# Inverse deviations of two groups by a power on GpSimd, and three searches ahead of the first row maxima

## What was changed

GpSimd gets a constant of -0.5. Ahead of the first tile of the third and of the fourth group that it normalises it raises the group's variance plus epsilon to the power -0.5, in one instruction of 128x24. ScalarE's two roots and VectorE's two `take_rstd` of these groups go. The statistics of tiles 40 to 63 are taken without a break, and the third search (`part_max(2)`) moves from a place between the row maxima to the place ahead of them.

```diff
+POWER_GROUPS = (2, 3)
...
-LARGEST_OF = {(-2, 4): 2, (-2, 7): 3, (0, 1): 4, (0, 3): 5, (0, 5): 6, (1, 0): 7}
+LARGEST_OF = {(-2, 7): 3, (0, 1): 4, (0, 3): 5, (0, 5): 6, (1, 0): 7}
...
+        minus_half = small[:, 9:10]
...
+            g.memset(minus_half, -0.5)
...
+            def take_power(group):
+
+                tiles = STATS_OF[group]
+                pool.wait_ge(variance_ready, group + 1)
+                pool.wait_ge(mean_ready, group + 1)
+                g.tensor_tensor(rstd[:, tiles], spread[:, tiles], minus_half.to_broadcast([P, tiles.stop - tiles.start]),
+                                ALU.pow).then_inc(rstd_ready, 1)
+
             def normalise(j):
+                if stats_of(j) in POWER_GROUPS and stats_of(j) != stats_of(j - 1):
+                    take_power(stats_of(j))
...
                         copy_pair(j)
-                        if j in (2, 5):
-                            take_root((j + 4) // 3)
...
             take_variance(2)
-            take_stats(40, 52)
-            take_rstd(2)
-            take_stats(52, 64)
+            take_stats(40, 64)
             take_variance(3)
-            part_max(0)
-            take_rstd(3)
-            part_max(1)
+            for i in range(3):
+                part_max(i)
```

## The computation

```python
def _layernorm(x, axis=-1, eps=1e-05):
    m = jnp.mean(x, axis=axis, keepdims=True)
    v = jnp.var(x, axis=axis, keepdims=True)
    return (x - m) / jnp.sqrt(v + eps)
...
x = L0_attn_x                                   # (32, 256, 128)
xn = _layernorm(x, axis=-1)
x = x + attn(xn, Wq, bq, ..., Wo, bo) + ffn(xn, ffn_weight, ffn_bias)
# attn: q, k = rope(xn @ W.T + b); softmax(q k / sqrt(8)) v; @ Wo.T + bo
# ffn:  amax = max(|xn|) over ALL of xn; scale = min(448 / amax, 448)
#       fp8(xn * scale) @ fp8(w * w_scale).T, unscaled, + bias
```

## The kernel as it stood

| | before |
|---|---|
| median of 3 runs | 453.58 us (451.81 to 454.99) |
| the profiled execution's own time | 453.21 us |
| its span | 451.4 us |
| PE busy | 411.1 us (91%) |
| DVE busy | 398.7 us (88%) |
| ACT busy | 374.8 us (83%) |
| POOL busy | 314.1 us (70%) |
| chain that ended last | PE 72%, DVE 9%, ACT 7%, issue 5%, SPq 3%, DMA 3% |

### One profiled run, no edit

One profiled execution on the slowest core, in us unless ns is written; L12 is line 12 of the kernel. 1 busy time (PEld: TensorE's weight loads), 2 busy tenths in 40 slices (PEclk: granted clock), 3 DMA queues, 4 the chain that ended last, 5 costly groups with the idle time before them and its releaser, 6 DMA issues.

```text
span 451.4 us, 15142 instructions
## 1 busy us (share of the span) xinstructions
PE 411.1 (91%) x5006; PEld 174.0 (39%) x5006; DVE 398.7 (88%) x644; ACT 374.8 (83%) x813; POOL 314.1 (70%) x403
## 2 busy tenths in 40 slices
PE   3576798999999999999999999999999999999994
PEld 1243233343434343434434343434343434344332
DVE  5799999999999999999999999999999999999522
ACT  3769487988888898888888888888898998888871
POOL 5789874788777777777777788777777777732332
PEclk9999599999999999999999999999999999999988
DMA  7960232424142423224242414142424133230000
GB/s 205 286 195 3 79 95 89 132 70 120 62 142 74 141 70 110 77 89 123 70 129 70 140 60 125 61 140 70 140 70 133 62 111 97 64 93 15 14 13 23
DMA packets 69178, 43.60 MB, mean 97 GB/s; under 512 B 3732, under 2 KB 65687, under 8 KB 69143
## 3 DMA queue, kind: packets, MB, share of 16 engines
q1 hardware_dynamic: 68614, 42.88, 31.1%
q10 hardware_dynamic: 528, 0.26, 0.2%
HBM read 21.89 MB, written 17.30 MB: 87 GB/s over the span
## 4 chain that ended last, share of the span: by engine, by line
PE 72%; DVE 9%; ACT 7%; issue 5%; SPq 3%; DMA 3%; ACTq 0%; DVEq 0%
PE ps_values L1086 26%; PE ps_cols L1055 21%; PE ps_side L1111 7%; ACT probs L657 6%; DVE maxima L894 5%; PE ps_side L1156 4%; PE ps_side L1116 4%; PE ps_side L1128 4%; PE ps_side L1150 3%; DMA xg<-in_L_attn_x 2%; DVE largest L795 1%; SPq L354 1%; PE ps_side L1121 1%; DVE stats L761 1%; PE ps_rows L1029 1%
## 5 line engine op out<-in xcount | busy, mean ns | idle before, releaser
L894 DVE TENSOR_REDUCE maxima<-ps_rows 128x4 f16<-128x1024 f32 x256 | 304.6, 1224 | 16.2 <-PE ps_rows L1029 15.8
L657 ACT ACTIVATE probs<-ps_cols 128x512 f32<-128x512 f32 x512 | 277.8, 597 | 29.7 <-PE ps_cols L1055 24.2
L1086 PE MATMUL ps_values<-probs,v_pad 128*32 128x256 f32 x2048 | 166.5, 393 | 2.4 <-ACT valuesT L704 1.3
L1055 PE MATMUL ps_cols<-q_stack,k_stack 32*128 32x256 f16 x1024 | 131.9, 275 | 8.5 <-ACT probs L657 1.5
L1029 PE MATMUL ps_rows<-k_stack,q_stack 32*128 32x256 f16 x1024 | 130.2, 277 | 4.1 <-DVE maxima L894 4.0
L1055 PEld LDWEIGHTS ps_cols<-q_stack,k_stack 32*128 32x128 f16 x1024 | 44.4, 92 | 96.2 <-ACT probs L657 53.4
L565 POOL TENSOR_SCALAR x_magic<-x_magic 128x256 f32<-128x256 f32 x32 | 12.9, 404 | 73.6 <-issue 37.2
L1086 PEld LDWEIGHTS ps_values<-probs,v_pad 128*32 128x32 f32 x2048 | 42.9, 108 | 51.6 <-issue 50.9
L1029 PEld LDWEIGHTS ps_rows<-k_stack,q_stack 32*128 32x128 f16 x1024 | 43.2, 93 | 8.4 <-DVE maxima L894 5.9
L512 POOL TENSOR_TENSOR turned<-turned,table 128x512 f32<-128x512 f32 x32 | 40.7, 1272 | 6.2 <-ACT turned L675 5.8
L675 ACT ACTIVATE turned<-ps_side,bias_cols 128x256 f32<-128x256 f32 x64 | 30.2, 472 | 16.1 <-PE ps_side L1111 15.0
(11 more groups left out here) (105 smaller groups left out, 436.5 us busy)
## 6 DMA issues: line engine op xcount, KB each, us to landing
q_stack<-scratch_q SPq DMA_DIRECT2D x32, 256.0 KB, 3.3
k_stack<-scratch_k SPq DMA_DIRECT2D x32, 256.0 KB, 3.8
scratch_q<-parts SPq DMA_DIRECT2D x16, 256.0 KB, 2.5
scratch_k<-parts SPq DMA_DIRECT2D x16, 256.0 KB, 2.5
out<-result SPq DMA_DIRECT2D x32, 128.0 KB, 1.8
xc<-xnT SPq DMA_DIRECT2D x14, 256.0 KB, 2.4
scratch_q<-parts SPq DMA_DIRECT2D x16, 128.0 KB, 2.2
scratch_k<-parts SPq DMA_DIRECT2D x16, 128.0 KB, 2.2
```

The source lines that it names most:

```text
L657: nc.scalar.activation(probs[:, h % 8, :], ps_cols[:, h % 2, :], ACT.Exp, scale=SCALE)\
L894: v.tensor_reduce(to, ps_rows[u % 2][:], AX.X, ALU.max, negate=True).then_inc(rows_reduced, 1)
L1055: ins = mm(ps_cols[:, j, kt * SEQ:(kt + 1) * SEQ], k_stack[rows, buf, t, kt * P:(kt + 1) * P], q_stack[rows, buf, t, :], start=True, stop= ...
L1086: ins = mm(ps_values[32 * j:32 * j + 32, g * SEQ:(g + 1) * SEQ], v_pad[:, buf, kt, h, :], probs[:, h % 8, kt * SEQ:(kt + 1) * SEQ], start= ...
```

## Measured

The kernel now needs 1.2% more time.

| | before | after |
|---|---|---|
| median | 453.82 us (451.81 to 454.99, 4 runs) | 458.86 us (456.61 to 460.96, 4 runs) |
| profiled execution's own time | 453.21 us | 458.50 us |
| its span | 451.4 us | 456.5 us |
| PE busy | 411.1 us | 413.8 us |
| DVE busy | 398.7 us | 397.4 us |

The ratio after to before is 1.0117, 95% interval 1.0094 to 1.0141: slower by 5.0 us. GpSimd's busy time grew by 8.7 us, VectorE's fell by 1.3. The ratios in this document are taken over fast runs alone; one run of all, 460.98 us of the kernel with the power for the third group alone, was slow and is left out of them.

What follows compares the result with a forecast made beforehand. The prediction took VectorE to bound the start and TensorE the loop behind it. From 453.6 us it subtracted a 1.5 us gain, about 452.1, and added 0.2: 452.3 us, range 450.0 to 457.0.

Steps and rivals of the forecast that it cites:

- The price of a power: On GpSimd, two added powers of 128x24, estimated at 1 us each from a plain 128x128 operation of 0.43 us.
- strongest counter-case: Powers slow on GpSimd: 5 us each, 6.3 us beyond the slack, 460 us; slower by over 1% got 0.14.
- Where GpSimd's lateness surfaces: GpSimd's chain up to the cut that k_stack needs was to move by +0.2 us with both powers.
- this slack of 1.9 us: Between the end of the cut for k_stack at 50.98 and its store at 52.90; the gain takes 1.5 of it.
- The break-even at 1.8 us a power: On GpSimd, the price of one power near which the change would neither gain nor lose time.
- The gain on VectorE: In the start, 3.3 us of refinements and a root wait removed from VectorE, about 1.5 us kept.
- The end moves with the start: What is won or lost by k_stack at 58.86 us passes to the end, the loop behind being TensorE-bound.

## Afterwards

### Why the prediction missed

The kernel got slower by 5.0 us because each of the two powers of 128x24 holds GpSimd for 4.19 us. With the powers replaced by a multiply of the same operands (0.23 us), which leaves the inverse deviations of these groups uncomputed, and nothing else changed, the kernel took 450.5 us beside 453.5 before, in place of 458.9: the powers' duration is the whole loss, and more.

Some names are needed for what follows. The third and the fourth group are tiles 16 to 39 and 40 to 63. A pair is four tiles, normalised by GpSimd and ScalarE and turned together by TensorE. The cut is GpSimd's split of the rotated k into two f16 parts; SyncE's queue stores them and loads them back as k_stack, for which TensorE waits at the end of the start. The row maxima are taken by VectorE from the scores of the first sequences.

- **The price of a power: the step that failed.** The prediction put 1 us on it, with no row for the operation, by way of a plain 128x128 operation of 0.43 us. Measured: 4.19 us, 4.30 with the step to the next instruction. GpSimd had been idle for 1.80 us, so both powers make it 2 x 4.30 - 1.80 = 6.8 us late; less the 1.9 us by which the cut had been done ahead of its store, that is 4.9 us, beside the measured 5.0. The prediction's strongest counter-case (5 us each, 460 us) had nearly the right price and got too small a chance. The range of 450 to 457 us held a power of up to about 3.5 us by that sum; for an operation without a row that was too narrow.
- **Where GpSimd's lateness surfaces: right, but half of it.** The prediction named the cut of the k parts. It ended 6.8 us later, and the store of the k parts left 5.0 us later, 0.08 us behind it, so this slack of 1.9 us was read rightly. But the powers also held up the pairs and so the row maxima, which the prediction counted as a pure gain of 1.5 us. Ahead of the k store SyncE's queue issues four loads that wait for the first maxima, and they left at 53.71 in place of 49.13, 4.6 us later. The queue needs 3.77 us from there to the k store (49.13 to 52.90 before), which would have been 57.5 even with the cut done early; the cut moved it to 57.86, 0.4 us more. So the agreement of 4.9 with 5.0 is in part luck: the sum left out a path that alone would have cost 4.6 us. With the third group's power alone (2.1 us slower) the lateness came through the maxima; with the fourth group's alone (3.0 us slower) it came through the cut, 0.2 us ahead of the maxima.
- **The break-even at 1.8 us a power: not tested.** It leaned on the cut alone. The points measured are 0.23 us (3.0 us faster) and 4.19 us (5.0 us slower); a straight line between them crosses at about 1.7 us, which is an estimate, and no run shows that the line is straight.
- **The gain on VectorE: right sign, too small.** Of the 3.3 us removed there (two reciprocals with their refinement, and a wait for a root) 1.5 us were to count. With the multiply, the first maxima were turned 2.5 us earlier, TensorE went on from k_stack 2.2 us earlier, and the kernel was 3.0 us faster (interval 1.5 to 3.9). The prediction feared that the third search for the largest value would wait for its pair; with the multiply it didn't, the three searches ran in one piece from 31.37 us, and with the powers it waited 3.25 us. Moving that search alone, without powers, gave 453.9 us, ratio 1.0018 (0.9987 to 1.0048), no measurable difference.
- **The end moves with the start: right within 3 us.** From k_stack on the profiled executions before and after both took 392.5 us (4,803 matmuls in the 393 us that are cut alike). With the multiply it was 395.2 us, so this profiled execution ended no earlier than before though it was 2.2 us ahead; TensorE's granted clock was at 1.2 GHz for longer in that execution (mean 0.967 beside 0.978).

### What to carry to other kernels

One instruction in place of ScalarE's root and VectorE's six small ones looks short in code and isn't short in time: they took 1.26 us on VectorE and 0.23 on ScalarE for 128x24, the power 4.19 on GpSimd. Before an operation of unknown price goes on the engine that feeds the others, price it, or work out the price at which the change breaks even and set the range by that. And an engine that is idle for 1.8 us has room for 1.8 us: what goes beyond is late on every path that it feeds, here both the pairs and the k parts. Ask of each path how late it becomes, and not of the one alone that has the least slack.

### What the hardware showed that was not expected

- A power on GpSimd costs about 157 ns a column of 128 partitions and 0.38 us fixed (1.01, 1.63, 2.26 and 4.19 us for 4, 8, 12 and 24 columns). Plain two-operand work is far cheaper there: the multiply of 128x24 took 0.22 us and one of 128x512 took 1.27 us, so 2.15 ns a column; the power costs some 73 times that. The Trainium skill, page "GPSIMD Engine Reference", section 3.1, has about 2.6 cycles an element for a two-operand elementwise operation, and section 1 has the clock of 1.2 GHz; together that is an estimate of 2.2 ns. By that the trace's plain operations agree, and the power doesn't belong to that class.
- TensorE's clock came back later. In both kernels the granted clock fell to 1.2 GHz near 44 to 45 us, behind waits of TensorE: before for row maxima (0.74 us ahead of 43.0, 1.45 ahead of 45.26), after for a pair from GpSimd (2.34 us ahead of 43.31). Before, it was 0.50 up to 57 us, 0.80 on the average of 57 to 60 us and 1.00 from 60 us; after, it was 0.50 up to 66 us and 0.64 over 66 to 69 us. So the scores behind k_stack took 0.39 us for the first in place of 0.28. The first result of the loop came at 92.9 us in place of 86.6, 6.3 us later where k_stack was 5.2 later. The extra 1.1 us goes with the clock, though no run changed the clock alone. In two traces the clock was back ahead of k_stack, and from there to the first result took 27.7 us (before) and 27.8 us (the changed kernel with one power cut into three instructions). In the five other traces it came back 3 to 5 us behind, and the same way took 28.8 to 29.2 us.
- The clock also fell near the end, in some executions and not in others: before to 1.2 GHz for some 3 us from 430 us on, with the multiply for some 7 us from near 429 us on, and after not at all up to GpSimd's last result at 448.1 us. From GpSimd's third-last result to its last took 22.4 us, 23.7 us and 21.0 us. So of the two executions in the table the one before lost 1.4 us at the end that the one after did not, which hides the extra 1.1 us from above, and the multiply's lost 2.7 us. The multiply's ten runs go the same way: 449.1 us at a mean granted clock of 0.985, 453.9 at 0.967.
- The Trainium skill, page "TensorE: Matmul & The Clock Gate", section "Part 1", has the same two levels, the lower one for an idle array. The traces agree on the levels, and near 44 us in that the clock fell where TensorE waited. Near 430 us of the execution before they don't: there TensorE was busy for 94% of 425 to 430 us, and the clock fell all the same.
